# A four-layer network on one core: in its attention layer, exponentials 13 instead of 17 half-steps behind the maxima, and the last layer's norms and matrix powers moved

## The chip, the cores and the metric

The kernel runs on one core of one Trainium2 chip. The metric is the device time of one execution in microseconds (us). The kernel before ran three times: 1600.84 us is the median, 1590.73 and 1611.18 us are the ends.

## The reference, cut to what matters

A residual network of four layers over x with 8 batches, 512 tokens and 128 features. Each layer computes

```python
xn = layernorm(x)
x = x + attn(xn) * silu(ffn(xn))
```

The change lies in layer 2 and at its border to layer 3.

- Layer 2, attn: 16 query heads in 4 groups that share keys and values, head size 8, rotary positions, softmax of q k^T / sqrt(128) over 512 keys, times v, then an output projection.
- Layer 2, ffn: a gate picks 2 of 8 experts, one 128x128 product each.
- Layer 3, attn: two state-space mixers (h = h A^T + x B, one step per token) and convolutions. The kernel computes the recurrence by doubling, so it needs the powers A, A^2, A^4, ... A^256 of both 32x32 state matrices.
- Layer 3, ffn: a router with 2 of 8 experts, tokens sorted by expert.

## The kernel before

**The attention's pipeline.** All five engines run one hand-written schedule over half-steps h from H0 to H1 (functions `attention_pe`, `attention_act`, `attention_dve`, `attention_pool`, `attention_sp`, from L1054). A batch is 32 half-steps. Each half-step has two tiles of a first pass and two of a second. The first pass (tile j, at h + LEAD) multiplies 128 queries of a head with all keys (L1081) and DVE takes the maxima over the keys (L1215). The second pass (tile n, at h) computes the scores again, keys by queries, with the negated maximum as one more row of the stationary operand's partner QS (L1077), and ACT takes the exponential (L1161). Every second half-step PE multiplies four tiles of exponentials with the values (L1091). The second pass is LEAD = 17 half-steps behind the first.

I call pos the place in the first pass, pos = h + LEAD. `batch_at(h, off)` (L978) is true at pos = 32 b + off, so an item with a fixed `off` keeps its place beside the maxima, and one with `LEAD + x` keeps its place beside the exponentials. Items that share the bank `misc` keep the order of the table OFF (L972).

**How the maxima reach the second pass.** A batch has four rows r of 16 tiles. When row r has its maxima, PE transposes them (item m0 to m3 at pos 9, 17, 25, 33, L1111), ACT negates them into nm (L1183), and SP writes them with one DMA into QS (L1384). PE waits for this DMA (`qm_load`, L1067) at the first exponential tile of the row, which is h = 32 b + 8 r, before it issues anything else of that half-step. So row 1 is needed at pos 32 b + 8 + LEAD.

**SP's queue.** SP issues DMAs in program order. At pos 32 b - 15, which is the same half-step as m1 of the batch before (17 = 32 - 15) and stands ahead of it in the code (L1370 ahead of L1381), it issues 12 DMAs of 64 KB that spread the next batch's queries (qhl, made on POOL at L1319 to L1325) over QS (L1378). At h = 32 b + 34 it stores the denominators (L1405) and four pieces of the numerators (L1407), which wait for the last copy of O (L1169). Then come the denominators' reload (L1413), DVE's reciprocal (L1262), its store (L1418) and spread (L1422), the product `ao` on POOL (L1352), the projection "wo" on PE (L1146) and x = x + ... on DVE (L1255 to L1257).

**The tail.** TAIL is the first half-step with no maxima. From there, every second half-step, DVE takes the statistics of layer 3's norm for batches 0 to 6 (`stats3`, L1023), POOL the root (`rstd3`), DVE the normed values (`normed3`, L1034), PE the transposes (`turned3`, L1010), DVE their copy (`xf3`) and PE the router's logits (`logits3`). From TAIL + 9 the powers run: PE multiplies (8 matmuls of 128 columns with their accumulation pairs, L1138 to L1139), DVE copies twice (L1279, L1280), nine copies in all; PE's last "wo" waits for them (L1144). Behind the loop the same five norm steps run for batch 7 (`norm3_*`, L1480 to L1507), POOL clears eight buffers (L1505, L1506), and DVE sorts the tokens (`sort_dve`, L245): the ranks come from PE (L1484) once DVE has `sel`, the slots release 64 scatters on POOL (L1799), and then two exponentials of ACT (L1489) feed the gates. Beside the scatters run the first 36 steps of the mixers (`moe3_pe`, `moe3_act`, `moe3_dve`), which need the powers and, on ACT and DVE, the gates (L1735). After the scatters the sorted rows are loaded and the experts begin (L1776, L1699).

Of the kernel before, what the change touches and what calls it, by code (L numbers as in the profile page):

```python
# [14 lines left out]
P = 128  # L15
# [63 lines left out]
def build(nc, a, out):  # L79
# [822 lines left out]
    def l1_pool():  # L902
# [7 lines left out]
        for k in BATCHES:  # L910
# [56 lines left out]
    LEAD = 17  # L967
# [5 lines left out]
           "f0": 21, "f1": 23, "m2": 25, "f2": 27, "f3": 29, "m3": 33, "wo": LEAD + 50}  # L973
# [7 lines left out]

    TAIL, LATER = NH - LEAD + 1, NB - 1

    def tail_at(h, off, n=LATER):
        b, rest = divmod(h - TAIL - off, 2)
        return b if rest == 0 and 0 <= b < n else None
# [20 lines left out]
    def misc_taken(item, b):  # L1007
        return taken, place[item, b] + 1
# [45 lines left out]
    def attention_pe():  # L1054
# [6 lines left out]
        for h in range(H0, H1):  # L1061
# [66 lines left out]
            if (b := tail_at(h, 3)) is not None:  # L1128
                PE.wait_ge(mx_sem, TILES * NB)
                turned3(b, bank[b % 2])  # L1130
            if (b := tail_at(h, 5)) is not None:
                logits3(b)
            if (k := tail_at(h, 10, 8)) is not None:
                PE.wait_ge(*misc_taken("m3", NB - 1))
                PE.wait_ge(pwc6, k + 1)
                for m in range(2):
                    c = cur[:, k % 2, m]
                    mm(misc[:, m * 256:m * 256 + P], c[:, 1, :], c[:, 0, :])  # L1138
                    last = mm(misc[:, m * 256 + P:m * 256 + 256], c[:, 0, :], c[:, 1, :])  # L1139
                last.then_inc(pw6, 1)  # L1140
            if (b := misc_at(h, "wo")) is not None:
                PE.wait_ge(ao_sem, b + 1)
                if b == NB - 1:
                    PE.wait_ge(pwc6, 9)  # L1144
# [58 lines left out]
    def attention_dve():  # L1203
# [7 lines left out]
        for h in range(H0, H1):  # L1211
# [46 lines left out]
            if (b := batch_at(h, LEAD + 41)) is not None:  # L1258
# [11 lines left out]
            if (b := tail_at(h, 4)) is not None:  # L1270
                xf3(b)
            if h == TAIL + 9:
                V.wait_ge(bd_load, 128)
                V.wait_ge(*misc_taken("f3", NB - 1))
                V.tensor_copy(pwT[0], cur[:, 0, :, 1, :]).then_inc(pwc6, 1)
            if (k := tail_at(h, 11, 8)) is not None:
                V.wait_ge(pw6, k + 1)
                both = misc[:].rearrange("p (m c n) -> p m c n", m=2, c=2)
                V.tensor_copy(pwT[k + 1], both[:, :, 1, :])  # L1279
                V.tensor_copy(cur[:, (k + 1) % 2], both).then_inc(pwc6, 1)  # L1280
# [11 lines left out]
    def attention_pool():  # L1292
        G.memset(QS[0][:].bitcast(F32), 0.0).then_inc(qs_zero, 1)
        for h in range(H0, H1):
            if batch_at(h, 33) == NB - 1:
# [51 lines left out]
            if (b := batch_at(h, LEAD + 48)) is not None:  # L1347
# [637 lines left out]
```

## Time and profile before

| what | us |
|---|---|
| median of 3 runs | 1600.84 |
| lowest, highest | 1590.73, 1611.18 |
| the profiled execution | 1612.52 |
| its span, first to last instruction | 1611.2 |
| mean granted TensorE clock | 0.821 of full |
| busy PE, DVE, ACT, POOL | 1195.8, 932.6, 723.9, 498.3 |

The profiled execution lies 11.7 us above the median. Its own time is 1.3 us longer than its span. In the rows, a line is that of the code, helpers included: every matmul made by `mm` has L101. "bank<-QS,KS" is the second pass, "bank<-KS,QS" the first.

### The profile page before, as it was taken

To read this page: it belongs to the slowest core of one execution; us is meant where nothing else is said; L and a number is where in the kernel's file an instruction comes from. 1 tells how busy PE (TensorE), PEld (TensorE's weight loads), DVE (VectorE), ACT (ScalarE), POOL (GpSimd) and SP (SyncE) were. 2 spreads that over 40 slices of the span, in tenths; PEclk is the share of its full clock that TensorE was granted. 3 is DMA by queue.
4 is the path that set the end of the run, shared out by engine and by line. 5 is a ranking of instruction groups with operands and counts; after the bars stand their busy time and mean duration, and the time that the engine had idled before them with its cause. 6 is when DMAs were issued, how large, how long until landed. Compare 5 with 4: busy or idle time off the path is not lost.

```text
span 1611.2 us, 22130 instructions
## 1 busy us (share of the span) xinstructions
PE 1195.8 (74%) x6178; PEld 651.3 (40%) x6178; DVE 932.6 (58%) x2524; ACT 723.9 (45%) x1886; POOL 498.3 (31%) x478
## 2 busy tenths in 40 slices
PE   5201999946945978888888888836679989888970
PEld 3100777743422423424424334422235545544550
DVE  5642777768356687877778776646433243534214
ACT  4442666651310476666566565402123453443434
POOL 1275344404024252343332531215721111211120
PEclk7555999976965798988889787765589999999995
DMA  9411122131013143233232330001110001100005
GB/s 330 143 54 50 55 59 58 54 111 50 3 32 106 21 113 107 38 104 91 56 99 55 98 106 17 3 16 38 51 36 25 23 26 27 29 24 25 22 23 157
DMA packets 74211, 102.14 MB, mean 63 GB/s; under 512 B 15368, under 2 KB 52912, under 8 KB 73648
## 3 DMA queue, kind: packets, MB, share of 16 engines
q1 hardware_dynamic: 63744, 80.14, 18.2%
q0 software_dynamic: 9344, 20.07, 3.8%
q8 instruction: 58, 0.95, 0.3%
q10 hardware_dynamic: 1008, 0.51, 0.1%
q14 instruction: 57, 0.47, 0.1%
HBM read 71.32 MB, written 30.29 MB: 63 GB/s over the span
## 4 chain that ended last, share of the span: by engine, by line
PE 49%; DVE 18%; POOL 10%; issue 10%; ACT 7%; DMA 5%; SPq 2%; POOLq 0%; ACTq 0%; DVEq 0%
PE bank L101 45%; DVE qmax L1215 5%; POOL x_scr L1799 4%; POOL x_scr L659 4%; PE bank L195 3%; DVE hT L634 2%; DVE ub L98 2%; ACT ST L530 1%; DMA yk<-y_scr 1%; POOL y_scr L664 1%; ACT hg L555 1%; SPq L1378 1%; DVE X L92 1%; DVE yk L98 1%; DVE XE L95 1%
## 5 line engine op out<-in xcount | busy, mean ns | idle before, releaser
L1215 DVE TENSOR_REDUCE qmax<-bank 128x1 f32<-128x512 f32 x512 | 328.8, 684 | 124.4 <-PE bank L101 119.7
L1161 ACT ACTIVATE ex<-bank 128x512 f32<-128x512 f32 x512 | 277.6, 594 | 204.5 <-PE bank L101 203.3
L101 PE MATMUL bank<-QS,KS 32*128 32x512 f32 x512 | 143.1, 550 | 60.7 <-DVE qmax L1215 54.4
L98 DVE SCALAR_TENSOR_TENSOR ub<-ST,decay,BXT 128x8 f32<-128x8 f32 x511 | 115.0, 225 | 97.6 <-ACT ST L530 79.1
L1804 POOL DMA_INDIRECT y_scr<-yb,di x72 | 70.1, 974 | 319.9 <-ACT yb L1761 315.2
L101 PE MATMUL bank<-KS,QS 24*128 24x512 f32 x512 | 153.9, 569 | 15.3 <-DVE qmax L1215 9.8
L530 ACT ACTIVATE ST<-ub 128x8 f32<-128x8 f32 x512 | 106.1, 207 | 125.5 <-DVE ub L98 105.6
L101 PE MATMUL bank<-ex,VA 128*32 128x512 f32 x1024 | 158.9, 697 | 0.0
L101 PEld LDWEIGHTS bank<-QS,KS 32*128 32x128 f32 x512 | 55.4, 202 | 200.2 <-ACT ex L1161 188.8
L92 DVE TENSOR_TENSOR vy<-ge,bank 128x512 f32<-128x512 f32 x72 | 49.5, 688 | 143.7 <-PE bank L101 125.7
L664 POOL DMA_INDIRECT y_scr<-yb,di x72 | 68.6, 953 | 112.5 <-ACT yb L561 110.1
L1345 POOL TENSOR_TENSOR ST<-ST,XNT 128x1024 f32<-128x1024 f32 x32 | 75.3, 2354 | 89.2 <-DMA ST<-gate_d 89.1
L101 PE MATMUL bank<-w,xT 128*128 x144 | 80.6, 642 | 17.4 <-ACT xT L1743 13.9
L490 PE MATMUL bank<-ident,xb 128*128 128x128 f32 x72 | 20.3, 282 | 91.8 <-DMA xb<-x_scr 91.8
L101 PE MATMUL bank<-w,vyT 128*128 x576 | 77.4, 278 | 6.8 <-ACT xT L1743 6.2
L101 PE MATMUL bank<-WA,xT 128*128 x144 | 78.1, 625 | 1.4 <-ACT xT L566 0.8
L101 PE MATMUL bank<-WB,hT 128*128 x576 | 76.2, 275 | 1.2 <-DVE hT L634 1.1
L1799 POOL DMA_INDIRECT x_scr<-XE,slot x64 | 63.8, 997 | 38.9 <-DVE bidf L339 19.7
L659 POOL DMA_INDIRECT x_scr<-XE,slot x64 | 61.5, 961 | 46.0 <-DVE long_l L92 26.8
L101 PE MATMUL bank<-wv,xT 128*128 x144 | 75.3, 605 | 0.0
L101 PEld LDWEIGHTS bank<-w,vyT 128*128 128x128 f32 x576 | 71.0, 194 | 7.6 <-issue 7.6
L101 PE MATMUL bank<-l_w,ST 128*128 128x128 f32 x512 | 73.9, 304 | 0.0
(300 smaller groups left out, 2183.3 us busy)
## 6 DMA issues: line engine op xcount, KB each, us to landing
ST<-gate_d SPq DMA_DIRECT2D x32, 512.0 KB, 5.3
x_scr<-in_fill SPq DMA_DIRECT2D x2, 4680.0 KB, 18.6
xb<-x_scr SPq DMA_DIRECT2D x144, 65.0 KB
yk<-y_scr SPq DMA_DIRECT2D x16, 512.0 KB, 4.2
QS<-qhl SPq DMA_DIRECT2D x96, 64.0 KB
w<-in_l_w SPq DMA_DIRECT2D x16, 256.0 KB, 4.7
scb<-in_l_s SPq DMA_DIRECT2D x16, 256.0 KB, 6.1
y_scr<-yb,di POOLq DMA_INDIRECT x144
```

Source lines behind the costliest of these rows:

```text
L92: return V.tensor_tensor(o, x, y, op)
L98: return V.scalar_tensor_tensor(out=o, in0=x, scalar=s, in1=y, op0=op0, op1=op1)
L101: return PE.matmul(o, l, r, start=start, stop=stop)
L195: last = PE.transpose(dst[:, q * P:(q + 1) * P], src(q), ident[:])
L530: A.activation(HT[:, t, :], ub[:], ACT.Tanh).then_inc(chain_h, 1)
L659: G.indirect_dma_start(x_scr0, bass.IndirectOffsetOnAxis(ap=slot0[:, k, i:i + 1], axis=0), XE0[:, i, :], None).then_inc(x0_sorted, 16)
L664: G.indirect_dma_start(y_scr0, bass.IndirectOffsetOnAxis(ap=di0[j % YR][:], axis=0), yb0[j % YR][:], None).then_inc(y0_out[j % YR], 16)
L1161: A.activation(ex[:, n % 8, :], se_bank[n % 3][:], ACT.Exp, scale=SM_SCALE).then_inc(ex_sem, 1)
L1215: V.tensor_reduce(qmax[:, b % 2, r, 4 * g + q:4 * g + q + 1], sc_bank[j % 3][:], AX_X, ALU.max).then_inc(mx_sem, 1)
L1345: G.tensor_tensor(own, own, XNT[:, b, q * P:(q + 1) * P].unsqueeze(1).to_broadcast([P, NE, P]), ALU.mult).then_inc(gated2, 1)
L1799: G.indirect_dma_start(x_scr, bass.IndirectOffsetOnAxis(ap=slot[:, k, i:i + 1], axis=0), XE[:, i, :], None).then_inc(x_sorted, 16)
L1804: G.indirect_dma_start(y_scr, bass.IndirectOffsetOnAxis(ap=di[j % YR][:], axis=0), yb[j % YR][:], None).then_inc(y_out[j % YR], 16)
```

## The change

- LEAD goes from 17 to 13. Items with a fixed place beside the maxima stay there, among them the maxima's transposes and the spread of the queries. The exponentials, the values' product, the copies of O and the store of denominators and numerators come 4 half-steps earlier against them. What was written LEAD + x and has its former sum as a number now (reload of the denominators 54, reciprocal 58, and so on to 67) stays beside the maxima.
- The store of denominators and numerators (pos 47) now stands ahead of the spread of the queries (pos 49) in SP's queue.
- The tail's statistics, roots and normed values start 8 half-steps later against the end of the maxima (h = 252), one batch each half-step. Their transposes, copies and logits move behind the last product with the values (h = 261 on).
- The powers leave the loop. PE makes them behind the last logits, two before the ranks' matmuls and six behind them, in bank 6; ACT makes the copies, ahead of its two exponentials for the gates.
- POOL's clearing of eight buffers waits for the last batch's normed values.

```diff
--- before.py
+++ after.py
@@ -964,13 +964,13 @@
     S.dma_start(cosk[:], a["rope_k"].rearrange("p (c n) -> p c n", c=2)).then_inc(*w2_sem.one(16))
     va_zero, va_ready, qs_zero = sem("attn_va_zero"), sem("attn_va_ready"), sem("attn_qs_zero")
 
-    LEAD = 17
+    LEAD = 13
     HALF = 32
     TILES = HALF * 2
     NH, NTILE = HALF * NB, TILES * NB
     H0, H1 = -LEAD - 38, NH + LEAD + 20
     OFF = {"xnT": -22, "q": -21, "qs": -19, "k": -17, "ks": -14, "lg": -12, "v": -6, "gT": -1, "m0": 9, "m1": 17,
-           "f0": 21, "f1": 23, "m2": 25, "f2": 27, "f3": 29, "m3": 33, "wo": LEAD + 50}
+           "f0": 21, "f1": 23, "m2": 25, "f2": 27, "f3": 29, "m3": 33, "wo": 67}
     LATE = ("q", "qs", "k", "ks", "f0", "f1", "f2", "f3")
     place = {nb: i for i, (h, nb) in enumerate(sorted(
         (HALF * b + off, (n, b)) for n, off in OFF.items() for b in range(NB)))}
@@ -979,11 +979,13 @@
         b, rest = divmod(h + LEAD - off, HALF)
         return b if rest == 0 and 0 <= b < NB else None
 
-    TAIL, LATER = NH - LEAD + 1, NB - 1
-
-    def tail_at(h, off, n=LATER):
-        b, rest = divmod(h - TAIL - off, 2)
-        return b if rest == 0 and 0 <= b < n else None
+    TAIL, LATER, DONE = NH - LEAD + 9, NB - 1, NH + 5
+
+    def tail_at(h, off):
+        return h - TAIL - off if 0 <= h - TAIL - off < LATER else None
+
+    def done_at(h, off):
+        return h - DONE - off if 0 <= h - DONE - off < LATER else None
 
     def pair_at(h):
         return range(2 * h, 2 * h + 2) if 0 <= h < NH else range(0)
@@ -1125,23 +1127,13 @@
                         mm(misc[:, 0:D], gx[q][:, e * P:(e + 1) * P], M["l2_w"][:, e * D:(e + 1) * D],
                            start=(e == 0), stop=False)
                     mm(misc[:, 0:D], w8T[:, q * P:(q + 1) * P], M["l2_eb"][:], start=False).then_inc(made, 1)
-            if (b := tail_at(h, 3)) is not None:
+            if (b := done_at(h, 0)) is not None:
                 PE.wait_ge(mx_sem, TILES * NB)
                 turned3(b, bank[b % 2])
-            if (b := tail_at(h, 5)) is not None:
+            if (b := done_at(h, 2)) is not None:
                 logits3(b)
-            if (k := tail_at(h, 10, 8)) is not None:
-                PE.wait_ge(*misc_taken("m3", NB - 1))
-                PE.wait_ge(pwc6, k + 1)
-                for m in range(2):
-                    c = cur[:, k % 2, m]
-                    mm(misc[:, m * 256:m * 256 + P], c[:, 1, :], c[:, 0, :])
-                    last = mm(misc[:, m * 256 + P:m * 256 + 256], c[:, 0, :], c[:, 1, :])
-                last.then_inc(pw6, 1)
             if (b := misc_at(h, "wo")) is not None:
                 PE.wait_ge(ao_sem, b + 1)
-                if b == NB - 1:
-                    PE.wait_ge(pwc6, 9)
                 for q in range(NQ):
                     last = mm(misc[:, q * D:(q + 1) * D], wl["ao"][:, q * P:(q + 1) * P], M["l2_wo"][:])
                 last.then_inc(made, 1)
@@ -1255,7 +1247,7 @@
                 stt(th[b % 2][:], tokens(misc[:]), 0.5, th[b % 2][:], ALU.mult, ALU.mult).then_inc(taken, 1)
                 V.wait_ge(*misc_taken("wo", b))
                 tt(x_tiles(b), x_tiles(b), th[b % 2][:], ALU.add).then_inc(x2_done, 1)
-            if (b := batch_at(h, LEAD + 41)) is not None:
+            if (b := batch_at(h, 58)) is not None:
                 V.wait_ge(den_in, 16 * (b + 1))
                 if b >= 2:
                     V.wait_ge(rec_out, 16 * (b - 1))
@@ -1267,17 +1259,8 @@
                     V.wait_ge(*pool3.at("ks", NB - 1))
                     V.tensor_copy(XE[:, :, D + 1], rk("token")).then_inc(filled, 1)
                 normed3(b)
-            if (b := tail_at(h, 4)) is not None:
+            if (b := done_at(h, 1)) is not None:
                 xf3(b)
-            if h == TAIL + 9:
-                V.wait_ge(bd_load, 128)
-                V.wait_ge(*misc_taken("f3", NB - 1))
-                V.tensor_copy(pwT[0], cur[:, 0, :, 1, :]).then_inc(pwc6, 1)
-            if (k := tail_at(h, 11, 8)) is not None:
-                V.wait_ge(pw6, k + 1)
-                both = misc[:].rearrange("p (m c n) -> p m c n", m=2, c=2)
-                V.tensor_copy(pwT[k + 1], both[:, :, 1, :])
-                V.tensor_copy(cur[:, (k + 1) % 2], both).then_inc(pwc6, 1)
 
     SCALES = [(wt, n, e) for wt, n in zip(W3, ("l3_sv", "l3_s", "l3_s1")) for e in range(NE)]
     sc_load = [sem(f"scale_load{k}") for k in range(2)]
@@ -1292,7 +1275,7 @@
     def attention_pool():
         G.memset(QS[0][:].bitcast(F32), 0.0).then_inc(qs_zero, 1)
         for h in range(H0, H1):
-            if batch_at(h, 33) == NB - 1:
+            if batch_at(h, 40) == NB - 1:
                 G.wait_ge(made, place["f0", NB - 1] + 1)
                 G.memset(ST[:, 0:2, :], 0.0).then_inc(zero6, 1)
             if (b := tail_at(h, 1)) is not None:
@@ -1344,7 +1327,7 @@
                     own = gx[q].rearrange("p (e t) -> p e t", e=NE)
                     G.tensor_tensor(own, own, XNT[:, b, q * P:(q + 1) * P].unsqueeze(1).to_broadcast([P, NE, P]), ALU.mult
                                     ).then_inc(gated2, 1)
-            if (b := batch_at(h, LEAD + 48)) is not None:
+            if (b := batch_at(h, 65)) is not None:
                 G.wait_ge(rec_in, 64 * (b + 1))
                 G.wait_ge(od_load, 64 * (b + 1))
                 if b:
@@ -1353,7 +1336,7 @@
 
     def attention_sp():
         for h in range(H0, H1):
-            if batch_at(h, 35) == NB - 1:
+            if batch_at(h, 42) == NB - 1:
                 S.wait_ge(zero6, 1)
                 for m in range(2):
                     for k in range(4):
@@ -1406,17 +1389,17 @@
                 for g in range(NG):
                     S.dma_start(wl["od"][32 * g:32 * g + 32, :],
                                 O[32 * g:32 * g + HD].rearrange("d r n -> d (r n)")).then_inc(od_load, 16)
-            if (b := batch_at(h, LEAD + 37)) is not None:
+            if (b := batch_at(h, 54)) is not None:
                 S.wait_ge(den_out, 16 * (b + 1))
                 if b:
                     S.wait_ge(rec_sem, b)
                 S.dma_start(rc[:, 0, :], den_d[b % 2].rearrange("g (x n) -> (g x) n", n=64)).then_inc(den_in, 16)
-            if (b := batch_at(h, LEAD + 42)) is not None:
+            if (b := batch_at(h, 59)) is not None:
                 S.wait_ge(rec_sem, b + 1)
                 if b >= 2:
                     S.wait_ge(rec_in, 64 * (b - 1))
                 S.dma_start(rec_d[b % 2].rearrange("g (x n) -> (g x) n", n=64), rc[:, 1, :]).then_inc(rec_out, 16)
-            if (b := batch_at(h, LEAD + 45)) is not None:
+            if (b := batch_at(h, 62)) is not None:
                 S.wait_ge(rec_out, 16 * (b + 1))
                 for g in range(NG):
                     S.dma_start(wl["rb"][32 * g:32 * g + 32, :],
@@ -1480,11 +1463,26 @@
     def norm3_pe():
         turned3(NB - 1, bank[(NB - 1) % 2])
         logits3(NB - 1)
-        PE.wait_ge(*r6.at("sel", 0))
-        mm(bank[5][:, 0:256], rk("below"), selm)
-        mm(bank[5][:, 256:512], rk("ones"), selm).then_inc(ranks6, 1)
+        for k in range(8):
+            PE.wait_ge(pwc6, k + 1)
+            for m in range(2):
+                c = cur[:, k % 2, m]
+                mm(bank[6][:, m * 256:m * 256 + P], c[:, 1, :], c[:, 0, :])
+                last = mm(bank[6][:, m * 256 + P:m * 256 + 256], c[:, 0, :], c[:, 1, :])
+            last.then_inc(pw6, 1)
+            if k == 1:
+                PE.wait_ge(*r6.at("sel", 0))
+                mm(bank[5][:, 0:256], rk("below"), selm)
+                mm(bank[5][:, 256:512], rk("ones"), selm).then_inc(ranks6, 1)
 
     def norm3_act():
+        A.wait_ge(bd_load, 128)
+        A.copy(pwT[0], cur[:, 0, :, 1, :]).then_inc(pwc6, 1)
+        for k in range(8):
+            A.wait_ge(pw6, k + 1)
+            both = bank[6][:].rearrange("p (m c n) -> p m c n", m=2, c=2)
+            A.copy(pwT[k + 1], both[:, :, 1, :])
+            A.copy(cur[:, (k + 1) % 2], both).then_inc(pwc6, 1)
         A.wait_ge(*r6.at("shift", 0))
         A.activation(ee, ee, ACT.Exp).then_inc(exp6, 1)
         A.activation(small[:, 6, :], small[:, 6, :], ACT.Exp).then_inc(exp6, 1)
@@ -1501,6 +1499,7 @@
 
     def norm3_pool():
         rstd3(NB - 1)
+        G.wait_ge(xn6, NB)
         for k in range(4):
             G.memset(lanes[k]["pad"][:], 0.0)
             last = G.memset(lanes[k]["cpad"][:], 0.0)
```

## Rows read from the trace of the kernel before

**Rows 1.** The page's part 4: shares of the chain that ended last.

```profile
PE 49%; DVE 18%; POOL 10%; issue 10%; ACT 7%; DMA 5%; SPq 2%; POOLq 0%; ACTq 0%; DVEq 0%
```

**Rows 2.** Tile views of qmax and ex: ns min/median/max, first and last start.

```profile
L1215 DVE TENSOR_REDUCE qmax<-bank x512: 626/681/693, 495.3 to 1006.1; 128x1 f32<-128x512 f32 x171
...
L1161 ACT ACTIVATE ex<-bank x512: 569/593/617, 527.3 to 1047.2; 128x512 f32<-128x512 f32 x171
```

**Rows 3.** Chain of waits, 652 to 670 us: start, us, what.

```profile
652.21 1.29 POOL qhl L1325
...
653.51 0.72 SPq L1378
...
662.11 7.13 DMA QS<-nm
...
669.33 0.58 PE bank L101 x3
```

**Rows 4.** Timeline of 652 to 670 us: start, us, engine, line, operation.

```profile
654.15 0.25 ACT L1183 ACTIVATE nm<-bank 16x128 fp32r<-16x128 f32 x1
...
660.84 0.50 PE L101 MATMUL bank<-QS,KS 32*128 32x512 f32 x2
```

**Rows 5.** View of waits, 530 to 1006 us: total us, times, longest.

```profile
PE bank L101 <- DMA QS<-nm: 0.3, 1, 0.3
```

**Rows 6.** SP's timeline: an od store, and the last spread.

```profile
663.35 3.33 SPq L1407 DMA_DIRECT2D od_l<-O  x4
...
912.98 9.31 SPq L1378 DMA_DIRECT2D QS<-qhl  x12
```

**Rows 7.** PE's timeline, 720 to 736 us: the experts' product at two clocks.

```profile
724.92 3.56 PE L101 MATMUL bank<-l_w,ST 128*128 128x128 f32 x16
...
730.49 2.05 PE L101 MATMUL bank<-l_w,ST 128*128 128x128 f32 x16
```

**Rows 8.** Timeline: exponentials behind the last maxima, and the last O.

```profile
1006.96 1.08 ACT L1161 ACTIVATE ex<-bank 128x512 f32<-128x512 f32 x2
...
1012.42 1.08 ACT L1161 ACTIVATE ex<-bank 128x512 f32<-128x512 f32 x2 [0.26 <-PE bank L101]
...
1051.22 0.58 ACT L1169 COPY O<-bank 128x512 f32<-128x512 f32 x1 [3.39 <-PE bank L101]
```

**Rows 9.** Timeline: the tail's norms, transposes, logits and last residual.

```profile
1012.73 0.69 DVE L92 TENSOR_TENSOR X<-X,th 128x512 f32<-128x512 f32 x1
...
1014.59 1.11 DVE L95 TENSOR_SCALAR XE<-X,ST 128x128 f32<-128x128 f32 x4
...
1047.64 0.66 PE L195 MATMUL bank<-ident,XE 128*128 128x128 f32 x4
...
1048.13 0.96 PE L101 MATMUL bank<-l_rw,XNT 128*128 128x8 f32 x8
1048.33 0.69 DVE L1045 COPY XNT<-bank 128x512 f32<-128x512 f32 x1 [0.98 <-PE bank L195]
...
1059.27 0.55 DVE L1262 RECIPROCAL rc<-rc 128x64 f32<-128x64 f32 x1 [0.48 <-DMA rc<-den_d]
...
1070.11 0.69 DVE L92 TENSOR_TENSOR X<-X,th 128x512 f32<-128x512 f32 x1
...
1073.86 4.37 DVE L95 TENSOR_SCALAR XE<-X,ST 128x128 f32<-128x128 f32 x4 [1.57 <-POOL ST L1052]
```

**Rows 10.** Timeline: one power's matmuls, and eight of that shape later.

```profile
1056.60 1.13 PE L101 MATMUL bank<-ST 128*128 128x128 f32 x8 [1.21 <-DVE ST L1280]
...
1067.31 2.04 PE L101 MATMUL bank<-l_wo,ao_l 128*128 128x128 f32 x8 [6.56 <-POOL ao_l L1352]
```

**Rows 11.** Timeline: ranks, the mixers' start, its early end, the experts' start.

```profile
1088.24 2.08 PE L101 MATMUL bank<-t,rk 128*128 128x256 f32 x4 [6.00 <-DVE t L92]
...
1099.71 0.69 ACT L1600 ACTIVATE pad<-bank,cv 128x512 f32<-128x512 f32 x1 [10.35 <-DVE gate L92]
...
1177.23 0.69 DVE L92 TENSOR_TENSOR hb<-hb,bank 128x510 f32<-128x510 f32 x1 [1.22 <-PE bank L101]
...
1183.47 0.21 DVE L95 TENSOR_SCALAR df<-xb,bidf 128x1 f32<-128x1 f32 x1 [5.55 <-DMA xb<-x_scr]
```

## The prediction

> **What bounds the kernel now.** I read the page's chain first: no engine holds it alone, PE half and DVE a fifth [rows 1]. Then the tile views of the two passes [rows 2]. They give three stages. Maxima alone run from 495.3 to 527.3 us: 32.0 us for 17 half-steps, 1.88 each. Both passes run to 1006.1: 478.8 us for 239 half-steps, 2.00 each. Exponentials alone run to 1047.2: 41.1 us for 17 half-steps, 2.42 each, though two exponentials of 0.593 need only 1.2. The first stage ends when exponentials may start, so LEAD decides it; the last is slow because the tail's norms and powers sit between the exponentials in PE's order.
>
> Third, the chain inside one batch [rows 3]. At 653.50 POOL has the next batch's queries, SP issues 12 spreads from 653.51, and behind them, at 662.11, the DMA of row 1's negated maxima. These had been ready since 654.15 + 0.25 = 654.40 [rows 4]: SP's order held them for 7.7 us. Then the DMA took 7.13 us to land, behind the spreads' data. PE took it at 669.33. The view of waits says what this cost: 0.3 us, once [rows 5]. So this path is nearly critical and its cover is just used up.
>
> **Part 1, LEAD from 17 to 13: the wait for row 1.** Spread and transpose keep their places beside the maxima; the exponential tile that needs row 1 moves from pos 32b + 25 to pos 32b + 21, four half-steps earlier. In batch 2 PE starts pos 32b + 21 at 660.84 [rows 4]. The DMA lands at 662.11 + 7.13 = 669.24. PE would stand 8.4 us, and with it everything queued behind its wait: this half-step's scores of both passes, so DVE's maxima and ACT's exponentials too, and the experts' product. Nothing covers it, since PE waits before it issues the first pass too. The last spread is also of 12 issues, in 9.31 us instead of 8.55 [rows 6], so the wait is there in all seven batches that have a next one. Six times 8.4 is 50.4. In batch 0 the half-steps are slower and the need comes later; I take half, 4.2. Sum 54.6.
>
> Corrections. After a wait DVE and ACT have no backlog, which returns up to 1 us each time, 7 in all. The store of numerators, 3.33 us of issue [rows 6], now goes ahead of the spreads. It waits for O, which is ready a half-step or two before the queries, so it delays their issue little, but its 256 KB are in the queues before theirs: 0 to 2 us each in six batches. I take 3 together. 54.6 - 7 + 3 = 50.6, so 50. Bounds: 38 (6.5 each) and 66 (10.4 each for six and 4.2).
>
> **The clock.** The same 16 matmuls take 2.05 us at full granted clock and 3.56 where most of them had half [rows 7], and they are what stands right behind the wait in PE's order. A PE that stood 8 us will probably meet them at half clock: +1.5 in the batches that have full clock there now, less in the others. I take 6 us, bounds 0 and 12. The Trainium skill, "TensorE: Matmul & The Clock Gate", section "What's actually happening", says that the low clock is the default and activity lifts it, so a PE that stood idle starts cold. By it every wait would be followed by such a stretch and the sum would stand at the upper bound; by the rows alone, in which the clock is low at this place in some batches without any wait, half of that. The forecast keeps the rows' value.
>
> **Part 2, the head.** Four half-steps of maxima alone become double ones. At steady rates that is 4 x (2.00 - 1.88) = 0.5 us. At half clock a double step may cost 3.56/2.05 of 2.00, which gives 4 x (3.48 - 1.88) = 6.4. I take 3. The path in maxima time is otherwise unchanged: the maxima are not fewer.
>
> **Part 3, the tail, against the last maximum at 1006.8.** Thirteen exponential half-steps remain, and nothing of layer 3 is between them on PE. Their pace is that of 1006.96 to 1012.42, four steps in 5.46 us, 1.37 each, with one projection inside [rows 8]. Last one: 1006.96 + 12 x 1.37 + 1.1 = 1024.5; then the product with the values and O's copy, ready at 1026.3 instead of 1051.8. That is 25.5 us earlier.
>
> Part of it is given back. DVE's norms of 7 batches can start behind the residual of batch 6, at 1013.4 [rows 9]. Statistics take from there to 1014.59, 1.2 us, and the normed values 1.11, so 7 x 2.35 = 16.5 us, to 1030. In DVE's order the seven copies of the transposes come next and only then the reciprocal. Transposes 0.66, logits 0.96, copy 0.69 [rows 9]: PE sets the pace with 1.65 us per batch, and the last copy ends about 1039 at full clock, 1044 at half. I take 1040.5. The denominators would be back at O + 7.5 = 1033.8 (1051.8 to 1059.27 now), so the reciprocal is some 6.7 us late. From it to the last residual it is 1059.27 to 1070.80 as before, 11.5: 1052 instead of 1070.8. Gain so far 18.8.
>
> The normed values of batch 7 take 4.37 us beside POOL's clearing and 1.11 without [rows 9]. The clearing waits now, so 3.3 us go. The eight memsets then lie beside the transposes, their copy and the logits, and POOL has nothing else to do until the slots; I price them at nothing there. If they held DVE's copy as they hold the normed values now, the 3.3 would come back. Gain 22.1 at the start of the sort (bounds 16 and 26).
>
> **Part 4, the powers.** Before, they lay under the DMAs of the denominators. One power is 1.13 us of PE plus 1.21 of turnaround; at half clock PE needs 2.04 for eight such matmuls, so 3.3 us [rows 10]. ACT's copies replace DVE's; I price them alike. Two powers go ahead of the ranks' matmuls, where PE stands 6.00 us now, from the logits' end to 1088.24 [rows 11]; 3.3 + 2.04 fits. The other six follow the ranks from 1088.24 + 2.08 = 1090.3: 6 x 3.3 = 19.8, to 1110.1, in the old time of the sort. ACT's exponentials for the gates are queued behind its copies, DVE's last steps wait for them, and the mixers' first ACT step, at 1099.71 now, comes at about 1111.9: 12.2 us late. The scatters cover some of it: the mixers' early part ends at 1177.9, the experts start at 1183.47 [rows 11], 5.6 us of slack. 12.2 - 5.6 = 6.6 us later start of the experts. At full clock 6 x 2.35 = 14.1 and it is 1 us. I take 6.6, bounds 1 and 9.
>
> **Sum**, against the profiled execution's 1612.5 (span 1611.2 and 1.3 around it): +50 +6 +3 -22.1 +6.6 = +43.5, so 1656. That execution lies 11.7 above the median; put on the median of 1600.84 it is 1644. A change under 2%, 32 us, is about what a measurement of this kernel cannot tell from none.
>
> **Rivals.**
> - A, no wait: the spreads or the maxima's DMA come early enough, for instance because POOL's queries are ready 8 us earlier once exponentials are not behind. Against it: both sides of rows 3 are tied to the maxima's places and do not move. Then +3 - 22.1 + 6.6 = -12.5: 1588, not slower. It decides if PE's wait at row 1 is under 3 us a batch. Chance 0.1.
> - B, the wait is there but half as long (4 us x 7 = 28, no loss of clock): some of the 7.13 us of landing is traffic that overlaps better, and PE and DVE catch up. 28 - 12.5 = +15.5: 1616. Chance 0.12.
> - C, the store ahead of the spreads stretches their landing by all of its issue, 3.3 us in six batches, and the low clock stays: 66 + 12 - 12.5 = +65.5: 1666. For it: the landing of 7.13 against 0.57 of issue says that the queues are full. Chance 0.15.
> - D, no wait, and the tail gains all (26), the powers cost 1 and the head 0.5: -24.5, 1576. Chance 0.03.
> - The forecast, 0.6: 1628 to 1660.
>
> Slower (above 1633) holds the forecast but for its lower edge (0.55), C (0.15) and a tenth of B (0.01): 0.71. Faster (below 1569) is D's better part: 0.02. Within 2% is the rest, 0.27. The range of 1606 to 1668 leaves A and D out (0.13), and some 0.05 beyond its ends.
>
> **What would show it.** In the profile after: a wait of PE on the DMA of nm of about 8 us in six or seven places, some 50 us in all, in the view of waits; spread, nm and od in SP's timeline with od ahead; last exponential some 18 us behind the last maximum; reciprocal started by DVE's own order, not by its DMA; first ACT step of the mixers after the last power. Wrong if PE waits for nm under 20 us in all, or if the stretch from first to last maximum is shorter than 530 us (510.8 now).

## The result, and the profile after

The changed kernel takes 1646.74 us (median of four runs, 1640.17 to 1655.7), the kernel before 1600.11 beside it (four runs, 1590.73 to 1611.18). The ratio is 1.0277, with a 95% interval of 1.0229 to 1.0325: slower. (This ratio, like those below, is formed from the single runs; the quotient of the two medians is 1.029.) Runs over 1.5% above the fastest of their kernel are left out of the ratios; below, that is two of e5's twelve. The profiled execution took 1655.7, its span 1654.4, at a mean granted clock of 0.812.

Where the time went, read from the tile views and the timeline of the two profiled executions:

| stretch | before | after | difference | forecast |
|---|---|---|---|---|
| start to the first maximum | 495.3 | 499.2 | +3.9 | 0 |
| first to last maximum (end) | 511.5 | 571.9 | +60.4 | +59 |
| last maximum to the sort's first copy | 75.5 | 50.1 | -25.4 | -22.1 |
| sort to the experts' first step | 101.2 | 105.6 | +4.4 | +6.6 |
| from there to the end | 427.8 | 427.6 | -0.1 | 0 |

The first stretch is code that the change doesn't touch; in the profiles of the runs below it takes 493.3 to 497.1 us. The page's shares of the chain show the shift from POOL to PE and issue against [rows 1]:

```profile
PE 53%; DVE 20%; issue 11%; ACT 7%; POOL 6%; DMA 3%; SPq 1%; ACTq 0%; POOLq 0%; DVEq 0%
```

The tile views, as [rows 2]:

```profile
L1207 DVE TENSOR_REDUCE qmax<-bank x512: 628/682/693, 499.2 to 1070.4; 128x1 f32<-128x512 f32 x171
...
L1153 ACT ACTIVATE ex<-bank x512: 570/597/631, 521.7 to 1090.2; 128x512 f32<-128x512 f32 x171
```

The first exponential comes 22.5 us behind the first maximum (32.0 before), the last one 19.8 behind the last (41.1 before). Both outer stages became shorter, and the middle, where both passes run, became longer by more.

**The wait.** The timeline of batch 2 in the changed kernel, 668 to 700 us (columns: start, us, engine, line, operation; behind it in brackets the idle time before it):

```profile
674.38 0.52 SPq L1388 DMA_DIRECT2D den_d<-O  x1
...
674.94 3.19 SPq L1390 DMA_DIRECT2D od_l<-O  x4
...
678.23 9.36 SPq L1361 DMA_DIRECT2D QS<-qhl  x12
...
678.65 0.25 ACT L1175 ACTIVATE nm<-bank 16x128 fp32r<-16x128 f32 x1
...
687.63 0.56 SPq L1367 DMA_DIRECT2D QS<-nm  x1
...
691.74 0.79 PE L101 MATMUL bank<-QS,KS 32*128 32x512 f32 x2 [6.14 <-issue]
...
692.47 3.42 PE L101 MATMUL bank<-l_w,ST 128*128 128x128 f32 x16
```

Row 1's negated maxima are ready at 678.90. SP has 12 spreads in hand from 678.23 and comes to their DMA at 687.63, 8.7 us late. PE stands until 691.74, at the matmul that needs them. The chain of waits goes through this gap in two steps:

```profile
682.94 2.65 PE bank L101 x19
685.59 6.14 issue
691.74 5.91 PE bank L101 x30
```

The view of waits, 495 to 1075 us, sums them up, against 0.3 us once in [rows 5]:

```profile
PE bank L101 <- issue: 45.2, 7, 7.4
```

The releaser is called "issue" here and not "DMA QS<-nm", so the row alone does not prove which DMA it is. That is what the first experiment is for.

### The profile page after: what moved, and what is told of

Same layout as the page of the kernel before. It is cut to its first block, busy times and chain, and to the rows that moved or that the text cites. A ratio compares the mean times of both kernels' runs of the same rounds, so it can differ in the third digit from the quotient of the medians.

```text
span 1654.4 us, 22121 instructions
## 1 busy us (share of the span) xinstructions
PE 1209.8 (73%) x6178; PEld 663.1 (40%) x6178; DVE 922.0 (56%) x2507; ACT 729.9 (44%) x1903; POOL 498.8 (30%) x478
## 3 DMA queue, kind: packets, MB, share of 16 engines
q1 hardware_dynamic: 63744, 80.14, 17.4%
## 4 chain that ended last, share of the span: by engine, by line
PE 53%; DVE 20%; issue 11%; ACT 7%; POOL 6%; DMA 3%; SPq 1%; ACTq 0%; POOLq 0%; DVEq 0%
PE bank L101 49%; DVE qmax L1207 6%; POOL x_scr L659 4%; PE bank L195 3%; DVE hT L634 2%; DVE ub L98 2%; ACT ST L530 1%; POOL y_scr L664 1%; DVE t L98 1%; DMA yk<-y_scr 1%; ACT hg L555 1%; DVE X L92 1%; DVE yk L98 1%; DVE hb L92 1%; DVE XE L92 1%
## 5 line engine op out<-in xcount | busy, mean ns | idle before, releaser
L530 ACT ACTIVATE ST<-ub 128x8 f32<-128x8 f32 x512 | 106.1, 207 | 125.3 <-DVE ub L98 105.6
L101 PE MATMUL bank<-w,xT 128*128 x144 | 80.9, 645 | 17.5 <-ACT xT L1742 14.0
L101 PE MATMUL bank<-l_w,ST 128*128 128x128 f32 x512 | 81.8, 325 | 3.5 <-ACT gt L1188 3.5
L101 PEld LDWEIGHTS bank<-l_w,ST 128*128 128x128 f32 x512 | 75.1, 233 | 14.0 <-ACT gt L1188 8.4
L1798 POOL DMA_INDIRECT x_scr<-XE,slot x64 | 64.4, 1006 | 34.2 <-issue 19.2
## 6 DMA issues: line engine op xcount, KB each, us to landing
x_scr<-in_fill SPq DMA_DIRECT2D x2, 4680.0 KB, 18.9
```

What stands on the lines that cost most here:

```text
L101: return PE.matmul(o, l, r, start=start, stop=stop)
L530: A.activation(HT[:, t, :], ub[:], ACT.Tanh).then_inc(chain_h, 1)
L1798: G.indirect_dma_start(x_scr, bass.IndirectOffsetOnAxis(ap=slot[:, k, i:i + 1], axis=0), XE[:, i, :], None).then_inc(x_sorted, 16)
```

## The experiments

Each ratio is to the kernel before, timed beside it on the same chip, with its 95% interval. The kernel before stood at 1606.09 us beside e1 to e4, at 1610.58 beside e5 to e7 and e9, and at 1607.51 beside e8 and e10 to e12.

**e1: row 1's maxima ahead of the spreads.** One edit to the changed kernel: in SP's program the loop over m0 to m3 moves up. Only m1 shares its half-step with the spreads, so only its order changes.

```diff
@@ attention_sp, in the loop over h
+            for r in range(4):
+                if (b := batch_at(h, OFF[f"m{r}"])) is not None:
+                    S.wait_ge(*misc_taken(f"m{r}", b))
+                    S.dma_start(QS[b % 2][24:P:32, r, :] ..., nm ...).then_inc(qm_load, 16)
...
             (the spreads of the queries)
-            for r in range(4):
-                ... the same four lines
```

> The changed kernel with one edit: in SP's order the DMA of row 1's negated maxima stands ahead of the 12 spreads. My theory: this order alone makes PE's wait of 45 us in seven places and the low clock behind it (14 us). Then both go, the stretch from first to last maximum falls from 572 to about 513 us, and the time is about 1588 us, some 12 under the kernel before. Rival: the DMA is late because the queues hold the numerators' store and not because it is issued late. Then it still lands near PE's need, the wait stays above 20 us and the time above 1615.

Measured: 1588.65 us, ratio 0.9898 (0.9854 to 0.9942). First to last maximum took 502.6 us instead of 571.9 (510.5 in e12, which is the same kernel). The group of PE's waits for "issue" is absent from its view of waits. SP's timeline at batch 2:

```profile
648.55 0.58 SPq L1356 DMA_DIRECT2D QS<-nm  x1
649.24 8.72 SPq L1366 DMA_DIRECT2D QS<-qhl  x12
```

The small DMA goes first and the spreads start 0.69 us behind it, 1.6 us after their queries are ready. PE takes row 1 without a stop. So the wait was for this DMA, held by SP's order, and this order alone made the difference between 0.9898 and 1.0277.

**e2: the same edit to the kernel before.**

```diff
 (before.py, LEAD = 17, the same four lines moved up)
```

> The kernel before with the same edit in SP's order. My theory: there the DMA's late landing is covered by the eight half-steps (0.3 us of wait), so the time stays at 1600 within 3 us. Rival: the path costs something there already that the view of waits does not show. Then it falls by 10 us or more.

Measured: 1606.21 us, ratio 1.000 (0.9967 to 1.0033). With a lead of 17 the order costs nothing, as its 0.3 us of wait [rows 5] had said. The edit is worth something only where the lead is short.

**e3: the new tail alone.**

```diff
 (after.py)
-    LEAD = 13
+    LEAD = 17
```

> The changed kernel with LEAD put back to 17: the tail's changes alone (norms, transposes, powers, clearing), and the denominators' store behind the spreads as before. My theory: the wait is gone, the maxima's stretch is 511 us as before, the stretch from last maximum to sort is some 56 us instead of 75, and the experts start 4 us later against the sort: -15 us, 1585. Rival: with four more half-steps of exponentials the powers behind the sort take back all that the loop gains, and the time is 1600.

Measured: 1585.35 us, ratio 0.9878 (0.9827 to 0.9929). First to last maximum took 501.7 us, last maximum to sort 56.7, sort to experts 103.6. The tail's part of the change, without the shorter lead, is a gain of 12 parts in a thousand, some 20 us.

**e4: the shorter lead alone, with the old tail.**

```diff
 (before.py)
-    LEAD = 17
+    LEAD = 13
-           ... "wo": LEAD + 50}
+           ... "wo": 67}
 (and 58, 65, 54, 59, 62 for LEAD + 41, 48, 37, 42, 45)
```

> The kernel before with LEAD 13 and the five fixed places, and its old tail: the lead's part alone. My theory: +59 us in the maxima's stretch (wait and clock), and -5 in the tail, where the last projection then waits for the powers at about 55 us behind the last maximum instead of for the denominators at 60: 1654. Rival: the wait belongs to the tail's new order or to the new places on DVE, and lead alone costs under 20 us: below 1620.

Measured: 1665.27 us, ratio 1.0374 (1.0319 to 1.043), which is +60 us. Its view of waits, over 495 to 1075 us:

```profile
PE bank L101 <- issue: 44.1, 7, 6.6
```

Last maximum to sort is 73.9 us, 1.6 less than before and not the 5 expected. In this profile first to last maximum takes 559.2 us, 47.7 more than before, where 59 was expected. The profile is the fastest of its four runs, 8 us under their median, and the part on the clock below comes back to it. In the timed runs the whole loss comes with LEAD. The distance from e4 to the changed kernel, 1.0374 to 1.0277 or 15.6 us, is what the tail gives beside it; each of the two ratios is known to half a per cent.

**e5: a lead of 15.** The changed kernel with LEAD = 15.

> The changed kernel with LEAD 15, SP's order as changed. The need for row 1 comes two half-steps later than at 13, and these two take 4 to 5 us. My theory, a landing at a fixed place beside the maxima against a need that moves with LEAD: the wait falls from 6.6 us a batch to about 2, 12 us in all, and the time is about 0.2% from the kernel before, either way. Rival: any lead below 17 upsets the order of the engines and costs in steps; then two half-steps cost half of what four do, +2% over a lead of 17 with the same tail, which is +1% over the kernel before.

Measured: 1609.48 us, ratio 0.9983 (0.9949 to 1.0017). Its profiled execution lies 18.9 us above its median, so only the wait is read from it:

```profile
PE bank L101 <- DMA QS<-nm: 21.6, 6, 4.3
```

That is 21.6 us of wait, not the 12 expected. With 15 the store falls in the same half-step as the spreads and stands behind them in the code, so its place is that of e6 below, where the small DMA lands later: here too PE has it 6.8 to 7.2 us behind its issue in four of the batches. Against e3 (0.9878) two half-steps less cost 1.1%, four half-steps less 4.0%, so the rival, half the cost for half the half-steps, falls. Here the view names the DMA.

**e6: the store behind the spreads again.** In the changed kernel.

```diff
-            if (b := batch_at(h, LEAD + 34)) is not None:
+            if (b := batch_at(h, 51)) is not None:
```

> The changed kernel with the store of denominators and numerators back at its old place beside the maxima (behind the spreads and row 1's DMA), LEAD 13. The prediction took the new place for 0 to 2 us of loss a batch: then this run is 3 us faster than the changed kernel. The profile of the changed kernel speaks for the other side: from the first spread to the landing it shows 13.4 us where the kernel before has 15.7. Then the store's data behind the spreads slow the landing, the wait grows by 2 us in six batches, and this run is 10 us or more slower than the changed kernel, 3.5% over the kernel before.

Measured: 1653.54 us, ratio 1.0273 (1.0221 to 1.0324), equal to the changed kernel's 1.0277, which was timed in another set of runs. The loss of 10 us or more did not come, yet the mechanism that should bring it is in the profile. Batch 2 there:

```profile
675.66 8.53 SPq L1361 DMA_DIRECT2D QS<-qhl  x12
...
684.24 0.56 SPq L1367 DMA_DIRECT2D QS<-nm  x1
...
685.47 3.20 SPq L1390 DMA_DIRECT2D od_l<-O  x4
...
691.06 0.79 PE L101 MATMUL bank<-QS,KS 32*128 32x512 f32 x2 [8.00 <-issue]
```

The small DMA needs 6.8 us from issue to the matmul instead of 4.1, but the 12 spreads ahead of it are issued in 8.53 us instead of 9.36. From the first spread's issue it is 15.4 us instead of 13.5. The view of waits has 51.8 us instead of 45.2. Where those 6.6 us went shows in the last batch, where no next batch's queries are spread and PE waits in neither. First the changed kernel, then e6 (view of stretches: stretch and length, busy us of PE, PEld, DVE, ACT and POOL with counts, granted clock, DMA share, GB/s):

```profile
1007.00:1071.00 64.00, 52.50 (x334) 20.71 (x330) 42.37 (x67) 37.76 (x76) 15.30 (x9) 0.73 0.23 69
```

```profile
1016.00:1068.00 52.00, 40.32 (x332) 18.32 (x329) 42.21 (x67) 37.41 (x77) 15.35 (x9) 1.00 0.28 84
```

Nearly the same matmuls (334 and 332) take 12 us less at a granted clock of 1.00. The clock of one batch outweighs the wait in this pair of profiles. Whether it does in the timed runs is not shown; they say only that both places of the store cost the same within half a per cent. So in the total this experiment is without a verdict, and only for the wait has it one.

**e7: POOL's clearing early again.** The changed kernel without `G.wait_ge(xn6, NB)` ahead of the eight memsets.

> The changed kernel with POOL's clearing of eight buffers not waiting for the last normed values. Theory: the four normed values of the last batch take 4.4 us again instead of 1.1, and the stretch from last maximum to sort grows from 50 to 53 us. Rival: nothing is gained by the wait because the memsets then held the copy of the transposes and now do not: the stretch stays.

One run, 1644.91 us. Last maximum to sort took 51.1 us against 50.1. The normed values of batch 7, beside the memsets:

```profile
1109.31 0.53 POOL L1503 MEMSET pad<- 128x516 f32 x1
1109.39 2.13 DVE L95 TENSOR_SCALAR XE<-X,ST 128x128 f32<-128x128 f32 x4 [1.57 <-POOL ST L1054]
```

They take 2.13 us against 1.12 in the changed kernel, so the wait is worth 1.0 us here and not the 3.3 that [rows 9] promised. Both values come back beside the early memsets: 2.13 us in e2, 4.38 in e4, 4.37 in the kernel before. What decides between them, no run tells.

**e8: the gates' exponentials ahead of the power copies.** The changed kernel, with ACT's two exponentials moved up, behind its copies for k = 1 (the second power that PE makes).

```diff
         for k in range(8):
             A.wait_ge(pw6, k + 1)
             ...
+            if k == 1:
+                A.wait_ge(*r6.at("shift", 0))
+                A.activation(ee, ee, ACT.Exp) ...
+                A.activation(small[:, 6, :], ...) ...
```

> ACT's two exponentials for the gates go ahead of the copies of powers 2 to 7. Theory now (PE's powers hold the mixers, not the gates): the mixers' first ACT step stays some 28 us behind the sort, and the experts' start some 105.6 us behind it, as in the changed kernel; only DVE's gates come 15 us earlier. The recorded forecast's reason (the exponentials behind the copies hold them): the first ACT step comes some 15 us earlier, at about 17 us behind the sort, and the experts some 4 us earlier.

One run, 1652.94 us. From its timeline, the sort's first copy, the gates' last step and ACT's first step of the mixers:

```profile
1119.41 0.42 DVE L279 COPY t<-bank 128x256 f32<-128x256 f32 x1 [1.38 <-PE bank L101]
...
1136.59 0.19 DVE L92 TENSOR_TENSOR gate<-small,gate 128x32 f32<-128x32 f32 x1
...
1145.33 9.76 PE L101 MATMUL bank<-XNT,m_in 128*128 128x512 f32 x16 [1.04 <-ACT ST L1485]
1147.50 0.69 ACT L1600 ACTIVATE pad<-bank,cv 128x512 f32<-128x512 f32 x1 [2.31 <-PE bank L101]
```

The gates are ready at 1136.8, 10 us earlier against the sort and not the 15 expected. The mixers' first ACT step is at 1147.50, still 28.1 us behind the sort. PE's first product for the mixers, which stands behind the last power and ACT's copy of it, holds that step. The experts start 105.9 us behind the sort (105.6 in the changed kernel).

**e9: the powers woven into the mixers.** e1, with three powers made around the ranks' matmuls and the last five each ahead of one of PE's mixer steps and copied behind one of ACT's, in bank 3.

```diff
+        for i in range(EARLY):
+            if 3 <= i < 8:
+                power_pe(i)
...
+            if i < 5:
+                power_act(i + 3)
```

> Row 1's DMA first as in the first experiment, and the powers taken off the path to the mixers: three steps before and right behind the ranks, the other five between the mixers' first eight products, in a bank that these don't use, with the gates' exponentials ahead of them. Theory: the mixers' first ACT step is 17 us behind the sort's start as in the kernel before, not 28, the experts start when the scatters let them, 101 us behind the sort's start, and the time is 1 to 4 us below the first experiment's, so some 1.2% under the kernel before. Rival: PE's and ACT's order between powers and mixers' products delays the mixers as much as the powers did ahead of them. Then it equals the first experiment's.

Measured: 1584.88 us, ratio 0.9852 (0.9814 to 0.989). ACT's first mixer step comes 17.5 us behind the sort, and sort to experts takes 101.55 us (105.6 after, 101.8 in e1). e1 and e9 were not timed side by side, so three more kernels were: e9 with LEAD = 17 (e10), e9 again (e11) and e1 again (e12).

> Woven powers and row 1 first, with LEAD 17 in place of 13. Theory (the lead itself brings nothing; the gain is the tail's): ratio to before as e9's second run in this call, within 0.5%, about 0.985 to 0.99. By counts alone it would be a little slower: the last exponential comes four half-steps later behind the last maximum (2.4 at most of 1.37 each, about 5 us, of which the norms' chain covers some), and the head is four half-steps longer at 1.9 instead of 2.0, so nothing there. Rival (a shorter lead does bring something): over 10 us slower than e9's kernel.

> The kernel of e9 again, beside e10 and e12 on one chip: ratio 0.985 as before if the powers' weave is worth something, within its interval of e12's if not. Theory: 4 us (0.25%) under e12, the powers no longer between sort and mixers.

> The kernel of e1 again, on the same chip as e11: ratio 0.990 to before; e11 4 us below it by the theory, the same by the rival (the scatters covered the powers anyway: sort to experts' start took 101.8 in e1 and 101.2 in the kernel before).

| kernel | us | ratio |
|---|---|---|
| e10, woven powers, lead 17 | 1584.65 | 0.9853 (0.9806 to 0.99) |
| e11, woven powers, lead 13 | 1585.16 | 0.9848 (0.9801 to 0.9895) |
| e12, e1's kernel, lead 13 | 1585.40 | 0.9849 (0.9802 to 0.9896) |

The three medians lie within 1 us, and each ratio is known to half a per cent, 8 us. e1's kernel stood at 0.9898 the first time and stands at 0.9849 here. So the weave brings nothing that these runs can tell: in the profiles of e11 and e12 the stretch from sort to experts is 100.65 and 104.7 us, but in e1's, whose powers are not woven, it is 101.8. The shorter lead brings nothing that they can tell either, once row 1 doesn't wait. In the profiles, first maximum to sort takes 556.3 and 558.4 us with a lead of 17 (e10, e3) and 554.4 to 565.4 with 13 (e1, e9, e11, e12): what the short lead saves behind the last maximum, 5 to 10 us, stands against a middle that is longer on the mean. Why it is longer stays open. Each of the three is 1.5% faster than the kernel before, less than the 2% that would be called faster here, but with 1 outside its interval; and e3 shows that this part is the tail's. The simplest kernel is e1's, or e3's, which differs from the changed one in the number 17 alone and stands at 0.9878.

## Why the forecast was near, step by step

The forecast was 1644, in a range of 1606 to 1668. 1646.74 was measured. The case that it named likeliest is the one that the runs show; its terms were not all right.

- **The wait, 50 forecast, 45.2 seen.** Mechanism, places and count are as forecast (seven waits; [rows 3] and [rows 4] moved by four half-steps), and batch 0's half term of 4.2 fits: PE stands 6.3 us there, and the half-step becomes 4.3 longer. Two other steps of the sum were wrong, with opposite signs. The six full waits are 6.5 us each and not 8.4, because of the landing: 7.13 us were taken from [rows 3], and after the change it is 3.6 to 4.2 in these batches; the spreads' slower issue and later start give back about 1 us of that. And the 7 us that DVE and ACT were to give back did not come: by the starts of the maxima, the seven half-steps that hold the wait take 62.0 us and took 16.9, so 45.1 more for 45.2 us of wait. That 50 lies so near 45 is in part luck; without the 7 it would have been 57.6. (The lower bound does not come out of its own terms either: six times 6.5 and 4.2 are 43.2, not 38.) The step that put the store ahead of the spreads as a cost of 0 to 2 us had the wrong sign. In batch 2 the store's issue ended at 678.13 and the queries were ready at 677.99, so the spreads started 0.24 us behind the queries (0.3 to 0.4 in the five others). With the store ahead PE has the small DMA 13.5 us behind the first spread, with the store behind it 15.4 (e6). The Trainium skill, "DMA: Bandwidth & Descriptors", section "Queues, rings and completion order", says that each DMA engine takes one queue's descriptors in order, though a later one may finish its write first. The traces fit this in that PE has the 8 KB only 3.6 to 7.2 us after their issue, where it waits for them, behind SP's larger transfers; they don't show the order inside a DMA engine.
- **The clock, 6 forecast, some 14 seen in this pair of profiles.** The term was mis-sized, and its upper bound of 12 too. The view of stretches shows PE behind the wait of batch 3, all the time busy and at half clock:

```profile
765.00:772.00 7.00, 7.00 (x34) 4.40 (x30) 3.78 (x18) 2.17 (x4) 0.00 (x0) 0.50 0.01 2
```

  In batch 5 the product right behind the wait, 2.05 us at full clock in [rows 7], reads

```profile
909.20 3.78 PE L101 MATMUL bank<-l_w,ST 128*128 128x128 f32 x16
```

  It takes 3.2 us or more in all seven batches with a wait; in the kernel before it did in four of the seven, and with a lead of 13 and no wait (e9, e12) it takes 2.05 in all seven. From the starts of the maxima, the three half-steps behind row 1's place take 69.1 us over these batches and took 55.2: +13.9. PE was at full clock ahead of the stop, stood 6 to 7 us, and met the work behind it at 1.2 GHz. So the stop costs more than its length. In batch 0 the clock was low here before too, and there the three half-steps lose only 1.7.

  Part of this comes back later in the batch. In e4's profile the three half-steps lose 17.3 us against the kernel before, and the rest of the seven batches gains 15.9. For the whole price, take first to last maximum without the seven half-steps at the wait's place: 496.6 to 509.2 us in the five profiles with the stop (after, e4, e6, e7, e8), 504.4 on the mean, and 487.0 to 498.4 in the four without it at the same lead (e1, e9, e11, e12), 494.3 on the mean. So by estimate the stops cost some 10 us beyond their own length, through the low clock behind them; the 14 are one pair's. The rule that the forecast weighed and took at half ("TensorE: Matmul & The Clock Gate", "What's actually happening", of the Trainium skill: the low clock is the default) would have given the upper bound, 12, and is nearer to both numbers.
- **The head, 3 forecast, none seen.** From the first maximum to the start of the 21st half-step it is 38.6 us against 38.5, by the starts of the maxima. The half clock that the forecast feared there did not come.
- **Wait, clock and head together**, 59 forecast, come to 60.4. A wait five too long, a clock eight too short and a head three too long cancel; the last 1.2 is spread over the batches.
- **The tail, -22.1 forecast, -25.4 seen.** The view of its timeline, as [rows 8] and [rows 9]:

```profile
1085.48 1.94 PE L101 MATMUL bank<-ex,VA 128*32 128x512 f32 x8
...
1093.42 0.59 ACT L1161 COPY O<-bank 128x512 f32<-128x512 f32 x1 [2.63 <-PE bank L101]
...
1098.20 0.79 SPq L1396 DMA_DIRECT2D rc<-den_d  x1
...
1099.05 0.63 PE L195 MATMUL bank<-ident,XE 128*128 128x128 f32 x4
...
1100.33 0.64 PE L195 MATMUL bank<-ident,XE 128*128 128x128 f32 x4
...
1101.01 0.69 DVE L1047 COPY XNT<-bank 128x512 f32<-128x512 f32 x1 [0.59 <-PE bank L195]
1101.61 0.55 DVE L1254 RECIPROCAL rc<-rc 128x64 f32<-128x64 f32 x1
...
1112.26 0.69 DVE L92 TENSOR_TENSOR X<-X,th 128x512 f32<-128x512 f32 x1
...
1116.01 1.12 DVE L95 TENSOR_SCALAR XE<-X,ST 128x128 f32<-128x128 f32 x4 [1.57 <-POOL ST L1054]
```

  Two of its steps missed. O is ready at 1094.0, 22.9 behind the end of the last maximum at 1071.1, where the forecast had 19.5: 3.4 later, because the last products with the values ran at half clock, 1.94 us for what took 1.07 in the middle of the batches. And the reciprocal is not 6.7 us late behind DVE's copies. The forecast took 1.65 us for each batch's transposes and logits, adding their durations. In the trace they overlap, and a batch takes 1.28 us (1099.05 to 1100.33). The last copy ends at the reciprocal's start, 3.4 us behind the issue of its DMA at 1098.20. In the kernel before, where the reciprocal waited for that DMA, it was 3.4 too, so by estimate the data arrive just then, 30.5 behind the last maximum, in any order; the forecast had the reciprocal at 33.7. So the gain is 3.3 more than forecast. The normed values of batch 7 take 1.12 us, as forecast, and this pair of profiles has the whole 3.3; e7 says that beside the early memsets they can also take 2.13, and then the clearing's new place is worth 1.0.
- **The powers, +6.6 forecast, +4.4 seen.** The timeline, as [rows 10] and [rows 11]:

```profile
1127.15 2.08 PE L101 MATMUL bank<-t,rk 128*128 128x256 f32 x4 [1.08 <-DVE t L92]
1129.02 1.92 PE L101 MATMUL bank<-ST 128*128 128x128 f32 x8
...
1131.88 2.08 PE L101 MATMUL bank<-ST 128*128 128x128 f32 x8 [0.95 <-ACT ST L1485]
...
1143.99 2.08 PE L101 MATMUL bank<-ST 128*128 128x128 f32 x8 [0.95 <-ACT ST L1485]
...
1148.15 0.19 DVE L92 TENSOR_TENSOR gate<-small,gate 128x32 f32<-128x32 f32 x1
1149.27 0.69 ACT L1599 ACTIVATE pad<-bank,cv 128x512 f32<-128x512 f32 x1 [1.88 <-PE bank L101]
```

  A power takes 3.03 us at half clock (3.3 forecast), and the mixers' first ACT step comes 28.1 us behind the sort, where it was 17.4: 10.7 us late, forecast 12.2. The reason given was not the one that binds. The gates, queued behind ACT's copies, are ready at 1148.34, 0.9 us before that step; PE, whose mixer products stand behind the last power, comes last. e8 moved the gates from 27.0 to 17.2 us behind the sort, and the mixers' step stayed at 28.1. The scatters cover all but 4.4 us of it, where the forecast's sum had them cover 5.6 of 12.2. The 4.4 is one profile's: with the same 28.1 us, sort to experts is 101.8 in e1 and 105.9 in e8, at a mean granted clock of 0.72 and 0.63 there, against 101.2 to 101.5 where the powers lie in the old tail (before, e2, e4).

Of the rivals, A (no wait) fell by the 45.2 us of wait; its 1588 is what e1 takes, where the wait is gone (1588.65). B's price of 28 us for a shorter wait fell by the 45.2. C's half about the store fell too (0.2 to 0.4 us of delay, and a shorter landing), but its half about the clock, 12 us, is about what came. The sum was close because its misses are of both signs: -5, +8 and -3 in the middle, -3.3 and -2.2 in the tail, and +3.9 from a stretch that the change doesn't touch.

## What to carry to other kernels

Before a consumer is moved nearer to its producer, list what stands ahead of the hand-over in every queue between them; here one small DMA behind twelve large ones turned a gain of 1 to 1.5% into a loss of 2.8%, and moving four lines up gave it back. Price a stop of the matmul engine with the low clock behind it (here some 10 us more on 45), not by its length alone. And try a compound change by its parts: the shorter lead shows no gain even where no wait comes with it (e10 against e11), and the gain that the runs show is the tail's (e3).

## What the runs showed of the hardware

With the store of 256 KB issued ahead of the spreads, the small DMA behind them is used 3.6 to 4.2 us after its issue (six batches of the changed kernel); with the store issued after it, 6.8 us in four batches (e6). Part of this is the spreads' slower issue, 9.2 us and more against 8.5: in e6's other two batches the spreads also took 9.2 us with no store ahead, and the small DMA was used 5.1 and 4.8 us after its issue. From the first spread it is 13.3 to 14.5 us with the store ahead and 14.0 to 15.4 without. Why is not shown.

Seven stops of 6 to 8 us put the low clock behind each of them, in all five profiles that have them; without the stops the low clock comes at other places of the batch, so the price over the whole stretch (some 10 us by estimate, from the nine profiles above) is less than the loss right behind the stops (14 to 21 us against the kernel before).

VectorE's four normed values take 1.12 us alone, and beside the same eight memsets of GpSimd 2.13 us in two profiles and 4.37 or 4.38 in two others.

The granted clock of one and the same batch was 0.73 in one kernel's profile and 1.00 in another's, and that alone made 12 us of 64. A difference of 10 us between two single profiles of this kernel is therefore no evidence until the clock of the stretch has been compared.
